# Quantisation ahead of a feed-forward: scaling on GpSimd, turned tiles 1 and 3 in their own banks, two weight roundings behind the last tile

### Which function is being tuned?

```
x = x + _L0_xattn_ref(_layernorm(x), ctx_512, ...)
x = x + _L0_ffn_ref(_layernorm(x), w_fc, w_proj)

def layer_norm(x):   (x - mean) / sqrt(var + EPS)
def absmax_quant(x):
    gamma = max(abs(x), axis=-1, keepdims=True)
    x_hat = clip(x * 128 / gamma, -128 + EPS, 128 - EPS)
    return x_hat * gamma / 128
def ternarize_weights(w):
    gamma = mean(abs(w))
    return sign(round(w / (gamma + EPS))) * gamma
def bitlinear(x, w):
    return absmax_quant(layer_norm(x)) @ ternarize_weights(w).T
h = gelu(bitlinear(x, w_fc))        # 512 -> 2048
return bitlinear(h, w_proj)         # 2048 -> 512
```

### Which lines change?

`quant_scale` on VectorE no longer multiplies the tile by 128 over its maximum; `quant_clip` on GpSimd does this ahead of the clipping. Turned tiles 1 and 3 go to banks 1 and 3 and no longer wait for `quant_lo` of the tile before; tile 2 still shares bank 7 with tile 0 and waits for tile 0. The feed-forward's first products into banks 1 and 3 wait for `quant_lo` of tiles 1 and 3 instead. Of the weight pieces rounded in this stage the last two are moved: ScalarE rounds them behind `quant_hi` of tiles 2 and 3 (steps t = 5 and 6), and GpSimd forms their remainders behind the last tile's quantisation.

```diff
--- before.py
+++ after.py
@@ -1308,13 +1308,14 @@
             e.wait_ge(*upon("dve_fq", "max", t))
             e.reciprocal(qrs[:, k, 6:7], qrs[:, k, 4:5]).then_inc(*done("dve_fq", "rmax", t))
             e.wait_ge(*upon("dve_fq", "rmax", t))
-            e.tensor_scalar(z, z, qrs[:, k, 6:7], -128.0, A.mult, A.mult).then_inc(*done("dve_fq", "q", t))
             e.wait_ge(*upon("act_fq", "root", t))
             e.reciprocal(qrs[:, k, 2:3], qrs[:, k, 1:2]).then_inc(*done("dve_fq", "r", t))
 
         def quant_clip(e, t):
-            z = xz[t % 4][:, :]
-            e.wait_ge(*upon("dve_fq", "q", t))
+            k, z = t % 4, xz[t % 4][:, :]
+            e.wait_ge(*upon("dve_fq", "rmax", t))
+            e.tensor_scalar(z, z, qrs[:, k, 6:7], -128.0, A.mult, A.mult).then_inc(*done("pool_fq", "q", t))
+            e.wait_ge(*upon("pool_fq", "q", t))
             e.tensor_scalar(z, z, 128.0, -128.0, A.min, A.max).then_inc(*done("pool_fq", "y", t))
 
         def quant_osc(e, t):
@@ -1337,12 +1338,12 @@
             e.activation(XTt(0, t), k4(q_bank(t)), ACT.Copy).then_inc(*done("act_fq", "hi", t))
 
         def q_bank(t):
-            return 7 if t < 4 else t
+            return 7 if t in (0, 2) else t
 
         def quant_turn(e, t):
             e.wait_ge(*upon("pool_fq", "y", t))
-            if t < 4:
-                e.wait_ge(*(upon("dve_fq", "lo", t - 1) if t else upon("dve_ox", "v", OX - 1)))
+            if t in (0, 2):
+                e.wait_ge(*(upon("dve_fq", "lo", 0) if t else upon("dve_ox", "v", OX - 1)))
             turn4(e, xz[t % 4], q_bank(t)).then_inc(*done("pe_fq", t))
 
         def pe_ox(e):
@@ -1389,7 +1390,7 @@
         def act_ox(e):
             round_w(e, first_ox + 3)
             for c in range(OX):
-                if c < OX - 1:
+                if c < OX - 3:
                     round_w(e, first_ox + c + 4)
                 for j in values_at(c):
                     value_hi(e, j)
@@ -1402,6 +1403,8 @@
                 quant_root(e, t)
                 if t > 2:
                     quant_hi(e, t - 3)
+                if t > 4:
+                    round_w(e, first_ox + OX + t - 4)
 
         def dve_ox(e):
             for c in range(OX):
@@ -1419,11 +1422,13 @@
                     quant_lo(e, t - 3)
 
         def pool_ox(e):
-            for c in range(OX):
+            for c in range(OX - 2):
                 rest_w(e, first_ox + c + 3)
             for t in range(NT):
                 quant_clip(e, t)
                 quant_osc(e, t)
+            for c in range(OX - 2, OX):
+                rest_w(e, first_ox + c + 3)
 
 
 
@@ -1470,6 +1475,8 @@
                     if f is not None:
                         if n == 0:
                             e.wait_ge(*upon("dve_fq", "lo", f))
+                        elif st == 0 and n in (1, 3):
+                            e.wait_ge(*upon("dve_fq", "lo", n))
                         if st:
                             e.wait_ge(*upon("act_f", "g", f - 1, n))
                         for kc in range(4):
```

### What does the profiler show before the change?

The page is one execution under the profiler, slowest core; times in us unless marked ns, Lnnn a source line. Parts: engine busy times, 40 slices in busy tenths (PEclk is TensorE's granted clock), DMA queues, the critical chain, the costliest instruction groups (busy, mean ns, idle before and its releaser), DMA issues.

```text
span 1645.7 us, 24561 instructions
## 1 busy us (share of the span) xinstructions
PE 1584.0 (96%) x9832; PEld 1347.7 (82%) x9832; DVE 937.4 (57%) x1531; ACT 732.5 (45%) x1231; POOL 665.3 (40%) x483
## 2 busy tenths in 40 slices
PE   7999999989999999989999989998989999999998
PEld 7898666878899998768889976876768888888887
DVE  6555664366545455587758667353666455554554
ACT  3113655322587765666511156333545334353342
POOL 3875542440498873421127634112432422212221
PEclk9999999999999999999999999999999999999999
DMA  4110003123222007200002100110011111111111
GB/s 167 52 65 28 2 2 117 56 84 126 97 89 65 14 1 268 93 1 1 1 8 70 52 27 1 50 39 26 21 33 39 49 61 52 45 50 47 53 57 45
DMA packets 28580, 88.52 MB, mean 54 GB/s; under 512 B 4154, under 2 KB 4282, under 8 KB 28215
## 3 DMA queue, kind: packets, MB, share of 16 engines
q1 hardware_dynamic: 28468, 86.96, 15.3%
HBM read 85.11 MB, written 1.84 MB: 53 GB/s over the span
## 4 chain that ended last, share of the span: by engine, by line
PE 84%; DVE 7%; ACT 4%; issue 4%; POOL 1%; ACTq 0%; DVEq 0%; POOLq 0%
PE PS L261 19%; PE PS L263 18%; PE PS L262 18%; PE PS L266 7%; PE PS L1125 4%; PE PS L1462 3%; PE PS L1477 2%; PE PS L561 2%; PE PS L952 1%; PE PS L585 1%; PE PS L1709 1%; PE PS L1697 1%; PE PS L551 1%; PE PS L569 1%; DVE xn L326 1%
## 5 line engine op out<-in xcount | busy, mean ns | idle before, releaser
L307 POOL TENSOR_TENSOR HL<-stg,HL 128x1024 fp32r<-128x1024 f32 (+2 forms) x111 | 243.7, 2197 | 510.1 <-ACT HL L302 492.0
L261 PE MATMUL PS<-XT,HL 128*128 128x448 f32 x608 | 224.7, 370 | 2.9 <-DVE XT L342 2.2
L263 PE MATMUL PS<-XT,HL 128*128 128x448 f32 x608 | 222.6, 366 | 0.0
L262 PE MATMUL PS<-XT,HL 128*128 128x448 f32 x608 | 222.6, 366 | 0.0
L302 ACT ACTIVATE HL<-stg 128x1024 fp32r<-128x1024 f32 (+2 forms) x111 | 104.5, 944 | 215.0 <-PE PS L263 199.2
L261 PE MATMUL PS<-HL,XT 128*128 128x512 f32 (+1 forms) x380 | 137.2, 361 | 2.0 <-POOL HL L307 1.2
L263 PE MATMUL PS<-HL,XT 128*128 128x512 f32 (+1 forms) x380 | 134.2, 353 | 0.0
L262 PE MATMUL PS<-HL,XT 128*128 128x512 f32 (+1 forms) x380 | 134.1, 353 | 0.0
L261 PEld LDWEIGHTS PS<-XT,HL 128*128 128x128 f32 x608 | 114.5, 188 | 15.6 <-DVE XT L342 3.3
L262 PEld LDWEIGHTS PS<-XT,HL 128*128 128x128 f32 x608 | 114.5, 188 | 9.6
L263 PEld LDWEIGHTS PS<-XT,HL 128*128 128x128 f32 x608 | 114.3, 188 | 9.6
(11 more groups left out here) (314 smaller groups left out, 3805.2 us busy)
## 6 DMA issues: line engine op xcount, KB each, us to landing
stg<-in_wst SPq DMA_DIRECT2D x87, 512.0 KB, 3.2
stg<-in_wst SPq DMA_DIRECT2D x16, 352.0 KB, 3.0
stg<-in_wst SPq DMA_DIRECT2D x16, 320.0 KB, 3.0
wsum<-in_wfc SPq DMA_DIRECT2D x8, 512.0 KB, 3.6
wsum<-in_wpj SPq DMA_DIRECT2D x8, 512.0 KB, 3.5
raw<-in_wfc SPq DMA_DIRECT2D x8, 512.0 KB, 6.3
stg<-in_wst SPq DMA_DIRECT2D x16, 256.0 KB, 2.5
raw<-in_wpj SPq DMA_DIRECT2D x7, 512.0 KB, 7.0
```

The lines of the kernel that those rows point to most:

```text
L261: e.matmul(out, lh, rh, start=start, stop=False)
L262: e.matmul(out, lh, rl, start=False, stop=False)
L263: return e.matmul(out, ll, rh, start=False, stop=stop)
L307: e.tensor_tensor(slot(k)[:, 1, 0:n], stg[k % NSTG][:, 0:n], slot(k)[:, 0, 0:n].bitcast(F), A.subtract).then_inc(*done("pool_w", k))
```

### How long did it take before?

| what | value |
|---|---|
| runs | 1648.77 us median of 3 (1647.23 to 1651.67) |
| the profiled execution | 1647.46 us, span 1645.7 us |
| TensorE (PE) | 1584.0 us busy, 96% |
| VectorE (DVE) | 937.4 us, 57% |
| ScalarE (ACT) | 732.5 us, 45% |
| GpSimd (POOL) | 665.3 us, 40% |
| chain that ended last | PE 84%, DVE 7%, ACT 4%, issue 4%, POOL 1% |

### Did it help?

Change in run time: -0.29%.

The changed kernel takes 1643.87 us (median of 10 runs, 1642.49 to 1646.42), the kernel before 1648.92 us (10 runs, 1647.23 to 1651.67). The ratio is 0.9971, 95% interval 0.9962 to 0.9981: by the ratio 4.8 us less, and between 3.1 and 6.3 us by the interval (1648.9 x 0.0029, x 0.0019 and x 0.0038); the medians lie 5.05 us apart. The changed kernel's profile has a span of 1641.1 us against 1645.7.

A forecast was written before the change was run, and what follows sets the result against it. The prediction took a loop of VectorE and ScalarE, not TensorE, to bound the kernel where the change acts. It summed 0.3 us (earlier first Gelu) and 1.8 us (vanished waits) to 2.1 us: 1646.7 us, range 1643.2 to 1650.2.

The forecast's parts named there:

- The loop of VectorE and ScalarE starts 1.4 us earlier.: Between cross attention's output product and first feed-forward tiles: without GpSimd's last subtractions and two VectorE scalings, about 0.9 + 0.5 us.
- The slow first scaling: First scaling on VectorE, overlapped by GpSimd's last weight subtractions: 1.03 us against 0.49 for the next.
- For later tiles nothing is gained.: Later tiles: the chain runs over ScalarE's centring, root and copy, so the 3.7 us between tiles stays.
- TensorE comes 4 us earlier and idles it away.: Own banks bring TensorE to the feed-forward some 4 us earlier; lead beyond the sum is idled before the second tile's Gelu.
- The rounding eats the loop's gain at the first Gelu, the waits of 1.8 us vanish: 2.1 us.: ScalarE's 1.04 us rounding leaves the first Gelu about 0.3 us earlier; its 1.8 us of waits for TensorE vanish.
- of either sign: TensorE's clock, granted at 0.50 for 2 us after an idle time: moving idle time may cost or save 1 to 2 us.

### Why was the prediction right in its chain and short in its sum?

The main cause of the measured 4.8 us is that TensorE's waits around the feed-forward's start went away or moved, in two shares. 2.2 us is a shorter chain through ScalarE: the second tile's first Gelu starts 33.37 us after VectorE's first sum into x instead of 35.54, and 1.9 us of that came with the banks alone. The rest is clock time, about 2 us: with the old chain kept and both long idle times of TensorE filled with matmuls that change no result, the kernel before became 2.1 us faster (ratio 0.9987, 0.9978 to 0.9995). 2.2 + 2.1 = 4.3 us, within the interval of 3.1 to 6.3 us; the other 0.5 us is not explained. The sum takes it that the changed kernel pays for no fall in this stretch, as in both of its profiles. Beside each other on one chip, the changed kernel took 1643.77 us and the kernel before with its idle times filled 1646.31 us: 2.5 us apart, close to the chain's 2.2 us.

Of the three edits the banks matter most. With the banks changed alone the kernel took 4.1 us less (ratio 0.9975, 0.9964 to 0.9987), and the scaling on GpSimd and the moved weight pieces together brought the second Gelu only another 0.25 us forward (33.62 to 33.37 us). Those two without the banks took 2.6 us off (ratio 0.9984, 0.9975 to 0.9993), so the gains of the edits overlap and do not add up.

- **"The loop of VectorE and ScalarE starts 1.4 us earlier."** Right in kind, 1.2 us in size (17.74 against 18.95 us from the first to the seventh sum). 0.8 us come from the first scaling (1.03 us on VectorE) and 0.4 us from the second. In the first tile VectorE stands idle for ScalarE's root, 0.18 us, and that was not in the sum. The rows of the changed kernel:

```profile
696.29 0.16 DVE L1309 RECIPROCAL qs<-qs 128x1 f32<-128x1 f32 x1
696.63 0.17 DVE L1312 RECIPROCAL qs<-qs 128x1 f32<-128x1 f32 x1 [0.18 <-ACT qs L1334]
```

- **The slow first scaling was GpSimd's doing.** It took 1.03 us and ended 0.27 us behind the last of GpSimd's three remainders; with those remainders moved away and the scaling still on VectorE, the loop was 0.55 us shorter (18.40 us). The Trainium skill ("SBUF — State Buffer", section "SBUF: two separate sides") says that VectorE in its two-port mode and GpSimd take one pair of ports by an exclusive lock, for a whole instruction. The trace agrees in kind, with 1.03 us beside the remainders and 0.49 us for the next tile's scaling.
- **"For later tiles nothing is gained."** Right: from the fourth sum on the tiles follow each other in 3.7 us in both kernels, since the chain goes through ScalarE's centring, root and copy and not through the scaling.
- **"TensorE comes 4 us earlier and idles it away."** Right. Its first feed-forward product starts at 708.0 instead of 711.7 us, 4.1 us nearer to the first sum, and it then waits 2.30 us for the second Gelu. The banks alone gave 1.9 us at the second Gelu, with the loop unchanged.
- **"The rounding eats the loop's gain at the first Gelu, the waits of 1.8 us vanish: 2.1 us."** Right: the first Gelu is 0.25 us earlier, the second 2.17 us. With the weight pieces back at their old places the second Gelu came another 0.5 us earlier, so moving them costs the chain 0.5 us; the timed runs are too wide to show it.
- **What failed is the place of the clock in the sum.** The prediction had it as a risk of 1 to 2 us "of either sign" and left it out of the sum, and so forecast 2.1 us where 4.8 were measured, more than twice as much. That 1643.87 us still lies in its range, 0.7 us above the lower end, is owed to the width of the range and not to the sum. Here the runs give the clock one sign, a saving. In the kernel before, TensorE idles 2.63 us for the shared bank and 2.0 us for the last turned quarter, and behind both its next products are soon waited for. A fall of the clock there cost 1.2 us (behind the first) or 1.6 us (behind the second: with it the stretch took 149.9 us, with both idle times filled 148.3 us). With the change the long idle time lies ahead of the third tile, where ScalarE leads and TensorE has time in hand: a fall there was seen in both profiles of the changed kernel, and with this idle time filled the stretch took the same 146.1 us without a fall. The fall also uses up time that TensorE would have idled later: ahead of the last turned quarter it then waits 0.43 us, and 2.0 us where no fall came before. In the timed runs the filling did not help and may have cost time: their median was 1645.53 us, 1.7 us above the changed kernel's, though the intervals overlap (ratio 0.9970 to 0.9997 against 0.9962 to 0.9981). A costly fall behind the 2.0 us in some of them would account for it, but the one profile of that kernel shows none.

Falls come in some executions and not in others: a profile with only the banks changed and one with the scaling back on VectorE showed the same 2.0 us idle time without a fall, one with the weight pieces back at their old places showed it with a fall. The Trainium skill ("TensorE: Matmul & The Clock Gate", section "What's actually happening") says that the gate's watch on TensorE's activity is free-running and isn't reset when a kernel starts. By that rule the same idle time may end in a fall in one execution and not in the next, and the traces agree: behind the 2.0 us the granted clock was 0.59 in the kernel before and 1.00 with the banks alone.

Left open: how often each kernel falls, as one profile shows one execution; and a further clock fall at about 1110 to 1124 us, behind a wait of TensorE of 5.5 us in another stage, which differs from profile to profile: between the two first profiles the changed kernel's lead grew there from 3.3 us (at the last sum of the feed-forward) to 4.4 us. Whether the change has any part in that was not tried.

### What carries over to other kernels?

Taking away a wait of TensorE is worth only what the next engine that it meets allows, so sum along that engine's chain. Then price the clock behind each idle time of TensorE: where TensorE led afterwards a fall cost 1.2 and 1.6 us here, where ScalarE led it cost nothing in the traces, and moving idle time from the first kind of place to the second was a gain of its own. A cheap test is to fill the idle time with matmuls that change no result: if the kernel gets faster by more matmuls, the clock was the cost. Time several runs of it, and fill all the long idle times together: with one of the two filled, the fall came behind the other, and the kernel was not measurably faster (ratio 0.9993, 0.9981 to 1.0006).

### What did the runs show of the hardware?

More work made the kernel faster: 18 more matmuls, about 4 us of TensorE time in two idle times, took 2.1 us (0.8 to 3.6) off. And a fall of the clock to 0.57 to 0.64 over 4 us cost between nothing and 1.6 us in the traces, by which engine led at that place.
